# A graph network layer on one core: VectorE's normalisation of two node tiles moved into the middle of the pair before

## The chip, the cores and the metric

The kernel runs on 1 core of a Trainium2 chip. The metric is the device time of one execution in microseconds (us); the lower, the better. A core has five engines with instruction streams of their own: TensorE (PE in the profile; its weight loads are PEld), VectorE (DVE), ScalarE (ACT), GpSimd (POOL) and SyncE (SP, which here only issues DMAs). They meet at semaphores. Each takes its instructions in order, so a wait holds back all that stands behind it on its engine.

## What is computed

The reference is one layer on 6250 nodes of 256 features and 106250 edges of 64 features. Cut to what the change touches:

```python
xn = _layernorm(x, axis=-1)                       # (x - mean) / sqrt(var + eps)
x = x + gnn(xn, edges) + mix(xn)                  # messages over edges, GRU; linear attention
x = x + ffn(_layernorm(x))                        # routed experts
# of gnn: the node parts of edge_in @ W1.T, h @ W_hh.T
# of mix: q, k, v = split(xn @ Wqkv); q = softmax(q over 32 features of a head) * 32 ** -0.5
```

The edge messages need, for each node, its products with W1 and W_hh; the attention needs q, k and v of each node. All are products of xn with one weight each, and they are made in the node loop.

## The kernel before

It runs in stages, one after the other: `prepare`, `nodes`, `edges`, `gru`, `routing`, `experts`, `combine`. The change lies in `nodes`, in its first part, **the node loop**. The nodes are cut into 50 tiles (NT) of 128 rows; a tile is an array of 128 partitions x 256 floats (128 KB). The loop takes them in 25 pairs; i counts pairs, j = 0, 1 the tile in it, t = 2i + j. On VectorE and SyncE the loop body holds four pairs (u = 0 to 3), six bodies (FOUR) take 24 pairs, and the last pair stands behind the loop. On TensorE and ScalarE the body holds one pair.

What each engine does for a pair, in its own order:

- **SyncE** (`two_tiles`, L567 to L582), for j = 0 and then j = 1: perhaps an edge load (`load_edges`, L503, 320 KB in pieces of 256 bytes, into `ea`); waits for xn of tile t and stores it (L574); loads `xt` of tile t + 2 (L575); waits for v and stores q and v (L577, L578); waits for qs and stores it (L580); waits for gh and stores it (L582, 384 KB). The load of `xt[:, 1]` for the next pair (L575, j = 1) so stands behind the wait for `qs` of tile j = 0 and the stores of qs and gh.
- **VectorE** (`two_tiles`, L840 to L884): normalises both tiles (L846, `xn` from `xt`, the semaphores `xt_in`, `x_tr` and `xn_st` ahead of it), then for each j perhaps makes edge rows (`make_rows`, L510 to L515, which wait for the edge load), and then the work on the products of the tile, from L856 (`pf`, waits for TensorE's `mm_pq`) over L858, L860 (`qe`), L865 to L868, L871 (`gh`, waits for `mm_ga`), L873 (waits for `mm_gb`), L879 (waits for ScalarE's exponential) to L883 (`qs`). I call L856 to L883 of tile j the work of j.
- **TensorE**: transposes both tiles of xn (L662), then for each j the products (L672 with `fused_w`, four weight loads with 512 columns twice; L672 with `whhT`; L683 with `wk`).
- **ScalarE**: copies both transposes out of PSUM (L754, `xnT`), and for each j copies q and v (L759, L761), takes the exponential (L763), which waits for VectorE's L860, and copies k (L765). Each pair begins with a table load.
- **GpSimd**: the scatters of edge rows (L522), ten for each set of edge rows that VectorE has made; nothing of the node tiles.

Which pairs of a body have edge rows is written out by hand:

```python
NODE_STEPS = ((0, 1), (2,), (3, 4), (5,))     # u = 0 and u = 2: at j = 0 and j = 1; u = 1 and u = 3: at j = 0 alone
...
if j < len(steps):
    make_rows(v, steps[j] % 2, turn + steps[j] // 2)
```

The last pair has them at both j. All of the stages behind the node loop start from its end: maximum of k, context, output of the attention, then the edges.

Of the kernel before, what the change touches and what calls it, by code (L numbers as in the profile page):

```python
# [47 lines left out]
FOUR = NT // 8  # L48
NODE_STEPS = ((0, 1), (2,), (3, 4), (5,))
T_NODE = EARLY // 2  # L50
T_TAIL = T_NODE + 3 * FOUR
# [390 lines left out]
def nodes(nc, s, a):  # L442

    with ExitStack() as ctx:
# [60 lines left out]
        def make_rows(v, h, turn):  # L505

            v.wait_ge(ea_in[h], 16 * turn + 16)
            v.wait_ge(scattered[h], 16 * STEP * (turn + 1))
            cols = ds((2 * turn + h) * STEP, STEP)
            v.tensor_copy(ea[:, h, :, ED:2 * ED].bitcast(F32R), ea[:, h, :, 0:ED]).then_inc(high_made, 1)  # L510
            v.tensor_copy(ea[:, h, :, AT_DST:AT_ROW].bitcast(I32).rearrange("p a b -> p (a b)"), s.dst_i[:, cols])
            v.tensor_copy(ea[:, h, :, AT_ROW:EW].rearrange("p a b -> p (a b)"), s.rowl[:, cols])
            v.tensor_copy(slot_i[:, h, :], s.pos[:, cols])
            v.wait_ge(high_made, 2 * turn + h + 1)
            v.tensor_tensor(ea[:, h, :, 0:ED].bitcast(F32R), ea[:, h, :, 0:ED], ea[:, h, :, ED:2 * ED], ALU.subtract).then_inc(meta, 1)  # L515
# [9 lines left out]
        with nc.Block() as block:  # L525
# [272 lines left out]
            def _(v):  # L798
# [38 lines left out]
                v.sem_inc(qs_ok, 2)  # L837
                base = ch.n

                def two_tiles(i, turn, steps):  # L840
                    for j in range(2):
                        t = 2 * i + j
                        v.wait_ge(xt_in[j], 16 * i + 16)
                        v.wait_ge(x_tr, t + 1)
                        v.wait_ge(xn_st[j], 16 * i + 16)
                        v.tensor_scalar(xn[:, j, :], xt[:, j, :], s.mean[:, ds(t, 1)], s.rstd[:, ds(t, 1)],  # L846
                                        ALU.subtract, ALU.mult).then_inc(xn_ok, 1)
                    for j in range(2):
                        t = 2 * i + j
                        if j < len(steps):  # L850
                            make_rows(v, steps[j] % 2, turn + steps[j] // 2)
                        ch.n = base + t * 8
                        o = t * 2 * H

                        v.wait_ge(mm_pq, t + 1)
                        ch.then(v.tensor_tensor(pf[:, :], s.bank[2][:, 0:H], s.b1b[:, :], ALU.add))  # L856
                        q_ps = s.bank[2][:, H:2 * H].rearrange("p (h e) -> p h e", e=DH)
                        ch.then(v.tensor_reduce(qred[:, 0, :], q_ps, AX.X, ALU.max))  # L858
                        v.wait_ge(qs_ok, t + 2)
                        v.tensor_tensor(qe[:, :].rearrange("p (h e) -> p h e", e=DH), q_ps,  # L860
                                        qred[:, 0, :].unsqueeze(2).to_broadcast([P, HEADS, DH]), ALU.subtract).then_inc(qsub, 1)
                        v.wait_ge(qsub, t + 1)
                        v.sem_inc(fr_pq, 1)

                        ch.then(v.tensor_copy(s.big_p[:, ds(o, H)], pf[:, :]))  # L865
                        ch.then(v.tensor_tensor(pf[:, :], pf[:, :], s.big_p[:, ds(o, H)], ALU.subtract))
                        ch.then(v.tensor_copy(s.big_p[:, ds(o + H, H)], pf[:, :]))
                        v.tensor_tensor(s.p3[:, ds(t * H, H)], pf[:, :], s.big_p[:, ds(o + H, H)], ALU.subtract)  # L868
                        v.wait_ge(gh_st[j], 16 * i + 16)
                        v.wait_ge(mm_ga, t + 1)  # L870
                        v.tensor_tensor(gh[:, j, 0:512], s.bank[4][:, :], s.bhhb[:, 0:512], ALU.add).then_inc(fr_ga, 1)  # L871
                        v.wait_ge(mm_gb, t + 1)
                        v.tensor_tensor(gh[:, j, 512:H3], s.bank[5][:, 0:H], s.bhhb[:, 512:H3], ALU.add).then_inc(fr_gb, 1)  # L873
                        v.wait_ge(fr_gb, t + 2)
                        v.sem_inc(gh_ok, 1)

                        v.wait_ge(qexp, t + 2)
                        qe_v = qe[:, :].rearrange("p (h e) -> p h e", e=DH)
                        ch.then(v.tensor_reduce(qred[:, 1, :], qe_v, AX.X, ALU.add))  # L879
                        ch.then(v.reciprocal(qred[:, 1, :], qred[:, 1, :]))  # L880
                        ch.then(v.tensor_scalar(qred[:, 1, :], qred[:, 1, :], DH ** -0.5, None, ALU.mult))
                        v.wait_ge(qs_st[j], 16 * i + 16)
                        v.tensor_tensor(qs[:, j, :].rearrange("p (h e) -> p h e", e=DH), qe_v,  # L883
                                        qred[:, 1, :].unsqueeze(2).to_broadcast([P, HEADS, DH]), ALU.mult).then_inc(qs_ok, 1)  # L884

                with v.Fori(0, FOUR) as k:
                    for u in range(4):
                        two_tiles(4 * k + u, T_NODE + 3 * k, NODE_STEPS[u])
                two_tiles(4 * FOUR, T_TAIL, (0, 1))
                ch.n = base + NT * 8  # L890

                v.wait_ge(k_ok, NT + 1)
# [13 lines left out]
                for m in range(2):  # L906
                    ch.then(v.reciprocal(den[:, m:m + 1], s.bank[2 + m][:, P:P + 1]))
                    ch.then(v.tensor_scalar(cx[:, m, :], s.bank[2 + m][:, 0:P], den[:, m:m + 1], None, ALU.mult))
                    last = v.tensor_tensor(cx[:, m, :], cx[:, m, :], blockmask[:, :], ALU.mult)
# [1151 lines left out]
```

## Time and profile before

| what | value |
|---|---|
| time, median of 3 runs (lowest to highest) | 3538.37 us (3530.35 to 3539.54) |
| time of the profiled execution | 3539.48 us |
| its span on the core | 3537.7 us |
| mean granted clock of TensorE | 0.815 of full speed |
| busy: PE, PEld | 2429.7 us (69%), 1794.6 us (51%) |
| busy: DVE, ACT, POOL | 2034.7 us (58%), 1196.9 us (34%), 1944.2 us (55%) |
| node loop | 407.2 to 1020 us of the span |

The busy share is a mean over stages with different limits. A row of the timeline gives the start in us, the duration in us, engine, line, operation, output and inputs, the number of instructions merged, and in brackets how long the engine had been idle before and what ended that. SPq is SyncE's queue: its row is the issue of a DMA, not the transfer. "DMA to landing" is the time from the issue of a transfer to the release of who waits for it.

### The profile page before, as it was taken

To read this page: it belongs to the slowest core of one execution; us is meant where nothing else is said; L and a number is where in the kernel's file an instruction comes from. 1 tells how busy PE (TensorE), PEld (TensorE's weight loads), DVE (VectorE), ACT (ScalarE), POOL (GpSimd) and SP (SyncE) were. 2 spreads that over 40 slices of the span, in tenths; PEclk is the share of its full clock that TensorE was granted. 3 is DMA by queue.
4 is the path that set the end of the run, shared out by engine and by line. 5 is a ranking of instruction groups with operands and counts; after the bars stand their busy time and mean duration, and the time that the engine had idled before them with its cause. 6 is when DMAs were issued, how large, how long until landed. Compare 5 with 4: busy or idle time off the path is not lost. (4 is left out here: it accounts for less than half of the span.)

```text
span 3537.7 us, 57188 instructions
## 1 busy us (share of the span) xinstructions
PE 2429.7 (69%) x12745; PEld 1794.6 (51%) x12746; DVE 2034.7 (58%) x4856; ACT 1196.9 (34%) x2703; POOL 1944.2 (55%) x1922
## 2 busy tenths in 40 slices
PE   2000267677753555599999999999899970998880
PEld 1000134343332433488888888888744460777770
DVE  8755655555541244466666666666566644555554
ACT  1000012111122343244444444444356520655540
POOL 1388666565567577677777777777600005222215
PEclk7555587787765556799999999999999955999995
DMA  5321244444443455355555555555644422222215
GB/s 190 108 62 58 83 148 150 146 148 142 144 130 111 121 167 173 108 158 155 155 159 158 159 155 156 159 158 159 132 116 133 131 91 87 82 65 88 74 37 151
DMA packets 438545, 451.76 MB, mean 128 GB/s; under 512 B 153193, under 2 KB 375199, under 8 KB 437297
## 3 DMA queue, kind: packets, MB, share of 16 engines
q1 hardware_dynamic: 361335, 255.29, 24.3%
q0 software_dynamic: 77136, 195.69, 19.1%
q14 instruction: 53, 0.43, 0.0%
q8 instruction: 21, 0.34, 0.0%
HBM read 309.72 MB, written 152.03 MB: 131 GB/s over the span
## 5 line engine op out<-in xcount | busy, mean ns | idle before, releaser
L522 POOL DMA_INDIRECT sorted_d<-ea,slot_i x830 | 870.0, 1048 | 427.3 <-issue 233.7
L1024 POOL DMA_INDIRECT qg<-q_tab,eb x880 | 847.0, 962 | 291.9 <-issue 229.1
L1156 DVE TENSOR_TENSOR big_s<-big_s,bank 128x257 f32 x880 | 368.7, 419 | 267.9 <-PE bank L1063 253.3
L1108 ACT ACTIVATE r_full<-hq 128x512 f32<-128x512 f32 x440 | 277.8, 631 | 608.5 <-DVE hq L1149 608.5
L1063 PE MATMUL bank<-r_full,onehots 128*128 128x257 f32 x1760 | 457.7, 382 | 0.9 <-ACT r_full L1108 0.9
L1053 PE MATMUL bank<-big_p,ohT 128*128 x1760 | 347.3, 279 | 0.0
L662 PE MATMUL bank<-ident,xn 128*128 128x128 f32 x100 | 25.2, 395 | 464.1 <-DVE xn L846 464.1
L1050 PE MATMUL bank<-w1c_high,eaT 128*128 128x256 f32 x880 | 321.8, 366 | 0.0
L1063 PEld LDWEIGHTS bank<-r_full,onehots 128*128 128x128 f32 x1760 | 302.6, 192 | 30.4 <-ACT r_full L1108 1.6
L1149 DVE TENSOR_TENSOR hq<-bank,qg 128x512 f32<-128x512 f32 x440 | 301.0, 684 | 16.1 <-DMA qg<-q_tab,eb 10.2
L1040 PE MATMUL bank<-ident_r,onehots 128*128 128x128 f32 x880 | 247.8, 346 | 89.4 <-DVE onehots L1141 85.3
L510 DVE CAST ea<-ea 128x640 fp32r<-128x640 f32 x83 | 42.5, 511 | 456.3 <-DMA ea<-in_edge_attr 452.5
L672 PE MATMUL bank<-fused_w,xnT 128*128 128x512 f32 x400 | 247.5, 777 | 35.6 <-ACT xnT L754 35.6
L662 PEld LDWEIGHTS bank<-ident,xn 128*128 128x128 f32 x100 | 15.0, 186 | 471.2 <-issue 469.8
L1051 PE MATMUL bank<-w1c_low,eaT 128*128 128x256 f32 x880 | 246.6, 280 | 0.0
L1055 PE MATMUL bank<-p,ohT 128*128 x880 | 240.9, 274 | 0.0
L1141 DVE TENSOR_TENSOR onehots<-iota_f,eb 128x256 fp32r<-128x256 f32 x440 | 184.2, 419 | 86.6 <-DMA eb<-sorted_d 83.9
L1041 PE MATMUL bank<-ident,eb 128*128 128x128 f32 x880 | 201.1, 280 | 0.0
L1040 PEld LDWEIGHTS bank<-ident_r,onehots 128*128 128x128 f32 x880 | 125.3, 142 | 137.4 <-ACT eaT L1103 59.6
L1853 POOL DMA_DIRECT2D y_d<-y x64 | 34.9, 549 | 279.4 <-DVE y L1824 279.2
L672 PEld LDWEIGHTS bank<-fused_w,xnT 128*128 128x128 f32 x400 | 96.4, 254 | 155.1 <-issue 110.6
L1050 PEld LDWEIGHTS bank<-w1c_high,eaT 128*128 128x128 f32 x880 | 169.7, 193 | 5.2
(293 smaller groups left out, 5282.4 us busy)
## 6 DMA issues: line engine op xcount, KB each, us to landing
eb<-sorted_d SPq DMA_DIRECT2D x110, 520.0 KB, 4.4
ea<-in_edge_attr SPq DMA_DIRECT2D x83, 320.0 KB, 3.7
gh_d<-gh SPq DMA_DIRECT2D x50, 384.0 KB
ght<-gh_d SPq DMA_DIRECT2D x50, 384.0 KB, 3.1
incoming<-in_L_ffn_w SPq DMA_DIRECT2D x16, 1024.0 KB, 5.2
qg<-q_tab,eb POOLq DMA_INDIRECT x880
sorted_d<-ea,slot_i POOLq DMA_INDIRECT x830
xt<-x_pad SPq DMA_DIRECT2D x102, 128.0 KB
```

Of the source, the lines that this page charges most:

```text
L522: g.indirect_dma_start(out=s.sorted_d, out_offset=OFF(ap=slot_i[:, h, j:j + 1], axis=0), in_=ea[:, h, j, :], in_offset=None).then_inc(scat ...
L672: last = nc.tensor.matmul(s.bank[bank][:, 0:right.shape[2]], xnT[:, j, c, :], right[:, c, :], start=c == 0, stop=c == 1)
L1024: g.indirect_dma_start(out=qg[:, q, j, :], out_offset=None, in_=s.q_tab, in_offset=OFF(ap=eb[:, c, n % LOAD, j, AT_DST:AT_ROW].bitcast(I32 ...
L1040: nc.tensor.transpose(bank[:, (2 + j) * P:(3 + j) * P].bitcast(F32R), onehots[:, n, j, :], ident_r[:, :])
L1050: nc.tensor.matmul(into, eaT[:, q, j, :], w1c_high[:, :], start=True, stop=False)
L1051: nc.tensor.matmul(into, eaT[:, q, j, :], w1c_low[:, :], start=False, stop=False)
L1053: nc.tensor.matmul(into, ohT[:, q, j, :], s.big_p[:, ds(block_of[j] * 2 * H + part * H, H)], start=False, stop=False)
L1055: last = nc.tensor.matmul(into, ohT[:, q, j, :], s.p3[:, ds(block_of[j] * H, H)], start=False, stop=True)
L1063: last = nc.tensor.matmul(s.bank[S_BANKS[n % 2][j]][:, 0:SW], onehots[:, n, j, :].bitcast(F32), r_full[:, n % 4, j, :], start=True, stop=True)
L1108: nc.scalar.activation(r_full[:, n % 4, :, 0:H], hq[:, n % 4, :, :], ACT.Relu).then_inc(r_ok, 1)
L1149: v.tensor_tensor(hq[:, n % 4, :, :].rearrange("p j f -> p (j f)"), s.bank[2 + b][:, :], qg[:, q, :, :].rearrange("p j f -> p (j f)"), ALU ...
L1156: v.tensor_tensor(rows, rows, s.bank[S_BANKS[n % 2][j]][:, 0:SW], ALU.add).then_inc(s_ok, 1)
```

## The change

VectorE's two normalisations leave `two_tiles` and become a function `normed(i)`. It is called once ahead of the loop for the first pair, and then, for pair i + 1, inside pair i, after the work of j = 0 and ahead of the edge rows and the work of j = 1. The last pair calls it for none. The other engines' programs are the same, and so are the waits that the normalisations carry.

```diff
-                def two_tiles(i, turn, steps):
+                def normed(i):
+
                     for j in range(2):
                         t = 2 * i + j
                         v.wait_ge(xt_in[j], 16 * i + 16)
                         v.wait_ge(x_tr, t + 1)
                         v.wait_ge(xn_st[j], 16 * i + 16)
                         v.tensor_scalar(xn[:, j, :], xt[:, j, :], s.mean[:, ds(t, 1)], s.rstd[:, ds(t, 1)],
                                         ALU.subtract, ALU.mult).then_inc(xn_ok, 1)
+
+                def two_tiles(i, turn, steps, last):
                     for j in range(2):
...
                                         qred[:, 1, :].unsqueeze(2).to_broadcast([P, HEADS, DH]), ALU.mult).then_inc(qs_ok, 1)
-
+                        if j == 0 and not last:
+                            normed(i + 1)
+
+                normed(0)
                 with v.Fori(0, FOUR) as k:
                     for u in range(4):
-                        two_tiles(4 * k + u, T_NODE + 3 * k, NODE_STEPS[u])
-                two_tiles(4 * FOUR, T_TAIL, (0, 1))
+                        two_tiles(4 * k + u, T_NODE + 3 * k, NODE_STEPS[u], False)
+                two_tiles(4 * FOUR, T_TAIL, (0, 1), True)
```

## Rows read from the trace of the kernel before

**Rows 1.** Windows, third body: us, busy (xcount) by engine, granted clock, DMA share, GB/s

```profile
600.80:699.50 98.70, 71.75 (x208) 38.47 (x208) 52.09 (x142) 19.16 (x44) 58.59 (x60) 0.78 0.47 146
```

**Rows 2.** Waits in the node loop: us in total, times, longest us

```profile
DVE ea L510 <- DMA ea<-in_edge_attr: 169.6, 37, 5.8
POOL sorted_d L522 <- DVE ea L515: 147.8, 32, 10.7
...
DVE pf L856 <- PE bank L672: 29.9, 23, 4.8
DVE gh L871 <- PE bank L672: 17.5, 23, 1.3
```

**Rows 3.** Timeline of DVE, third body, pair u = 0 into u = 1

```profile
600.87 0.73 DVE L846 TENSOR_SCALAR xn<-xt,mean,rstd 128x256 f32<-128x256 f32 x2 [3.08 <-issue]
...
607.73 0.42 DVE L856 TENSOR_TENSOR pf<-bank,b1b 128x256 f32<-128x256 f32 x1 [3.20 <-PE bank L672]
...
614.53 0.43 DVE L883 TENSOR_TENSOR qs<-qe,qred 128x256 f32<-128x256 f32 x1
620.64 0.50 DVE L510 CAST ea<-ea 128x640 fp32r<-128x640 f32 x1 [5.69 <-DMA ea<-in_edge_attr]
...
622.01 0.41 DVE L856 TENSOR_TENSOR pf<-bank,b1b 128x256 f32<-128x256 f32 x1
...
627.46 0.42 DVE L883 TENSOR_TENSOR qs<-qe,qred 128x256 f32<-128x256 f32 x1
627.88 0.73 DVE L846 TENSOR_SCALAR xn<-xt,mean,rstd 128x256 f32<-128x256 f32 x2
633.95 0.53 DVE L510 CAST ea<-ea 128x640 fp32r<-128x640 f32 x1 [5.33 <-DMA ea<-in_edge_attr]
```

**Rows 4.** Timeline of SP's queue, the same pair, behind the work of j = 0

```profile
616.05 0.41 SPq L503 DMA_DIRECT2D ea<-in_edge_attr  x1
...
617.47 0.35 SPq L575 DMA_DIRECT2D xt<-x_pad  x1
```

**Rows 5.** Timeline of ACT and PE between pair u = 0 and u = 1

```profile
623.47 0.42 ACT L763 ACTIVATE qe<-qe 128x256 f32<-128x256 f32 x1 [5.37 <-DVE qe L860]
...
623.79 0.35 ACT L765 COPY big_s<-bank 128x256 f32 x1
...
629.21 1.28 ACT L754 ACT_TABLE_LOAD   x1 [5.07 <-PE bank L662]
...
630.51 0.65 ACT L754 COPY xnT<-bank 128x256 f32<-128x256 f32 x2
...
630.93 6.61 PE L672 MATMUL bank<-fused_w,xnT 128*128 128x512 f32 x8 [1.39 <-ACT xnT L754]
```

**Rows 6.** Timeline of DVE, third body, pair u = 1

```profile
635.41 0.41 DVE L856 TENSOR_TENSOR pf<-bank,b1b 128x256 f32<-128x256 f32 x1
...
641.71 0.42 DVE L883 TENSOR_TENSOR qs<-qe,qred 128x256 f32<-128x256 f32 x1
642.77 0.42 DVE L856 TENSOR_TENSOR pf<-bank,b1b 128x256 f32<-128x256 f32 x1 [0.64 <-PE bank L672]
...
648.76 0.42 DVE L883 TENSOR_TENSOR qs<-qe,qred 128x256 f32<-128x256 f32 x1
```

**Rows 7.** Timeline of SP's queue, pair u = 1, behind the work of j = 0

```profile
643.78 0.35 SPq L575 DMA_DIRECT2D xt<-x_pad  x1
```

**Rows 8.** Source line L597, loads of 128 KB while scatters run (context part)

```profile
DMA to landing us min/median/max: 2.4/2.9/3.6
```

**Rows 9.** Source line L619, loads of 128 KB in the attention's output part

```profile
DMA to landing us min/median/max: 2.0/3.0/3.5
```

**Rows 10.** Timeline of SP, DVE and PE, context part: an edge load, then two loads

```profile
1050.90 1.37 SPq L597 DMA_DIRECT2D gh<-v_d  x2
...
1054.09 0.49 DVE L510 CAST ea<-ea 128x640 fp32r<-128x640 f32 x1 [17.60 <-DMA ea<-in_edge_attr]
...
1054.60 2.09 PE L707 MATMUL bank<-gh,vt 128*128 128x129 f32 x8 [7.99 <-DMA gh<-v_d]
```

## The prediction

> **What bounds the kernel now.** I read the windows first, to see how long a body of the loop takes: four pairs in 98.7 us, with no engine busy throughout (TensorE 71.75, GpSimd 58.59, VectorE 52.09 us, as the columns stand) [rows 1]. So a chain of waits sets the pace, and the waits of the loop tell which. VectorE loses 169.6 us in 37 waits for the edge load, and only 29.9 us at L856 and 17.5 us at L871 for TensorE's products; GpSimd is starved by VectorE for 147.8 us, so the scatters don't set the pace [rows 2].
>
> The timeline of one pair shows the chain. The work of j = 0 runs from 607.73 to 614.96 (7.23 us). Only then does SyncE, which waits for qs ahead of its next edge load, store and load on, and the load lands at 620.64, 5.68 us after that end. The work of j = 1 takes 5.87 us (622.01 to 627.88), and the next edge load lands 6.07 us later, at 633.95 [rows 3]. The two normalisations, 0.73 us, lie inside these 6.07 us: behind them VectorE still stands idle for 5.33 us. The late products of TensorE cost 3.20 us here at L856, since TensorE starts on a pair only when VectorE has entered it, at the first pair of a body after 3.08 us of VectorE's own loop start [rows 3]. In pair u = 1 the work of j = 0 takes 6.72 us, the gap to j = 1, which has no edge load, is 0.64 us, and the work of j = 1 takes 6.41 us (642.77 to 649.18) [rows 6]. Pair u = 2 repeats u = 0 without the wait of 3.20 us, u = 3 repeats u = 1, and the bodies are alike.
>
> **What the change gives.** The 50 normalisations themselves stay, at the same length. Nothing is gained by their leaving the head of a pair: the edge load of j = 0, issued only after qs of the pair before, hides them there, and it lands no sooner. What comes sooner are TensorE's products. ScalarE stands in between: it is in order, and xnT of the next pair has its place behind the exponential and the copy of k of j = 1, which end at 624.14. Then come the table load (1.28 us) and the copies, and TensorE starts its products 0.42 us after the first copy's start: 624.14 + 1.28 + 0.42 = about 625.8 in place of 630.93 [rows 5]. VectorE can't begin the work of j = 0 before 635.41 [rows 6]. So a lead of 5 us appears against waits of 3.20 us and less, and I take all waits for products at j = 0 as gone, those at L871 too; works that have no such wait take 5.87 us [rows 3]. Per body: u = 0: 3.20 + (7.23 - 5.87) = 4.56; u = 2: 1.36; u = 1: (6.72 - 5.87) + (6.41 - 5.87) = 1.39; u = 3 the same; together 8.70 us. Six bodies give 52.2, less 4.56 for the first pair of all, which gets no lead, plus 1.36 for the last pair: **49 us**. The list of waits holds 29.9 + 17.5 = 47.4 us for the same thing, of which 4.8 us (its longest, the first pair) stay and 12 x 0.64 = 7.7 us belong to the gaps priced below, so 35 us is the low end [rows 2, 6].
>
> **What the change costs.** VectorE now normalises tile j = 1 of the next pair ahead of the work of j = 1, and waits there for `xt[:, 1]`. That load stands on SyncE behind the wait for qs of j = 0, the stores of qs (128 KB) and gh (384 KB), where there is one an edge load, and the store of xn. Queued behind the waiting instruction on VectorE are the edge rows and the whole work of j = 1, and behind these SyncE's next edge load: the chain itself. The other two waits (`x_tr`, `xn_st`) cost nothing: the transposes are long done, and the store of xn is issued ahead of the load. Nor does normalising tile j = 0, 0.41 us inside the wait for the other.
>
> *Pairs u = 1 and u = 3 (12 of them).* The work of j = 0 ends at 642.13, the load is issued at 643.78, 1.65 us later [rows 6, 7]. How long it takes no row shows, as nobody waits for it now. Loads of the same 128 KB beside scatters take 2.4 to 3.6 us, median 2.9 [rows 8]; here 512 KB of stores have gone out just ahead, so I take 3.3 us, between that median and the 3.7 us of such a load right behind an edge load (1050.90 to 1054.60) [rows 10]. VectorE then starts the work of j = 1 at 1.65 + 3.3 + 0.41 = 5.36 us behind the end of j = 0, in place of 0.64: 4.7 us each, 56.6 us. Low end: 2.0 us, the shortest landing [rows 9], gives 3.4 us each, 41 us. High end: landing at 5.68 us behind the end of j = 0, as the edge load does in rows 3 with 320 KB more to move, gives 5.45 us each, 65 us.
>
> *Pairs u = 0 and u = 2 (12 of them).* The edge load already holds VectorE until 620.64; it is issued at 616.05, `xt` at 617.47 [rows 3, 4]. A load issued right behind an edge load landed 0.51 us after it (1054.60 against 1054.09) [rows 10]. This one is issued 1.42 us behind, so I take 0.8 us, plus the normalisation of 0.41: 1.2 us each, 14.4 us. Low end nothing (it lands first), high end 1.24 + 0.41 = 1.65 us each, 20 us. The last pair normalises nothing.
>
> **The sum:** 56.6 + 14.4 - 49 = +22 us. The profiled execution took 3539.48 us (its span 3537.7), 1.1 us above the median of the runs, so the forecast is 3561.5 by it and **3560 us** by the median. What follows the loop starts from its end and shifts whole. GpSimd doesn't take over: it is busy for 58.59 of 98.7 us and starved by VectorE [rows 1, 2]. TensorE's clock (0.78 granted in this body [rows 1], so between its two levels of 1.2 and 2.4 GHz) doesn't decide while TensorE has that lead.
>
> The row on landings (2.0 to 3.5 us, [rows 9]) has a rule beside it. The Trainium skill, "DMA: Bandwidth & Descriptors", section on the anatomy of one DMA, gives some 2.0 us fixed plus the bytes over 436 GB/s, stated for GpSimd's path; an estimate from it is 2.3 us for this load, by which the 12 pairs would cost 45 us in place of 56.6 and the sum would be +10 us.
>
> **The rivals.**
> (a) *A dear load.* `xt[:, 1]` is counted as landed only after the stores ahead of it. For it: edge loads beside such stores land late (5.68 us after the work [rows 3]); against it: loads beside scatters alone take 2.9 us [rows 8]. All at the high ends: 65 + 20 - 49 = +36 us, 3574 us. The Trainium skill, same page, section on queues, rings and completion order, says that a DMA's increment of its semaphore lands only after every earlier write of that DMA engine; by that rule (a) would hold.
> (b) *A wash.* The load takes 2.4 us [rows 8]: 12 x (1.65 + 2.4 + 0.41 - 0.64) = 46, and 5 us for the other pairs (0.4 each), less 49: +2 us, 3540 us. The change moves the wait without a gain.
> (c) *Faster, by SyncE's queue.* Products that come 5 us earlier let q and v be stored earlier, so the queue is emptier when the loads behind j = 0 go out. Then `xt` lands at 2.0 us and ahead of the edge loads (41 + 0 - 49 = -8), and the twelve edge loads of j = 1 land 0.5 us sooner, the spread between median and longest of such landings [rows 9] (-6): -14 us, 3524 us. It decides only where landings stay under some 2.3 us (49 + 6 - 10.6 = 44.4 us, or 3.7 for each of the 12 pairs); that all would be near the shortest speaks against it.
> (d) *The early xn isn't used.* If ScalarE's place for xnT didn't let TensorE start early, the 49 us stay and only the costs come: +71 us, 3609 us. The copies' inputs are all there at 624.14 [rows 5], so hardly.
>
> **How the numbers follow.** The forecast, slower by 11 to 30 us, 0.47; (a) 0.22; (b) 0.21; (c) 0.07; (d) 0.03. About 0.3% (10.6 us) is what a measurement of this kernel can tell from no change. The range takes in (b) and (a) with part of the low gain of 35 us: 3540 to 3583. It leaves out (c), (d) and the dear load with the low gain. Faster by over 0.3%: 0.07; within 0.3%: 0.21; slower: 0.72.
>
> **What would show it.** In the profile after: DVE L846 in two, the second with an idle time of some 4.5 us (u = 1, 3) ended by a DMA into xt, and 50 - 2 = 48 such tiles inside the bodies; the gap from L883 to L856 in u = 1 at about 5.4 us; L510 of u = 0, j = 1 some 1.2 us later against the end of j = 0; the waits of L856 and L871 nearly gone but for the first pair; L510 at j = 0 still about 6 us behind the end of j = 1; a body of some 101 us in place of 98.7. The prediction is wrong if the second normalisation hardly waits, if edge loads land at other distances, or if the works of j = 0 stay at 7 us.

## The result, and the profile after

The changed kernel takes 3561.78 us, the median of 4 runs (3557.98 to 3564.75); the kernel before takes 3538.44 us beside it (4 runs). The ratio is 1.007, with a 95% interval of 1.0053 to 1.0088: slower by 0.7%, 23 us. The profiled execution has a span of 3560.4 us, 22.7 us more than before (3537.7).

First the window of the third body of four pairs, from its first edge rows to those of the next body: us, busy (xcount) of PE, PEld, DVE, ACT and POOL, granted clock, DMA share, GB/s.

```profile
617.70:720.10 102.40, 68.82 (x209) 36.96 (x208) 50.46 (x142) 19.19 (x44) 59.12 (x60) 0.83 0.45 140
```

The body takes 102.4 us in place of 98.7 [rows 1], and no engine is busier than it was by more than 0.6 us. So the difference is in the waits. Those of the node loop (407 to 1044 us of the span) in the changed kernel; us in total, times, longest us:

```profile
POOL sorted_d L522 <- DVE ea L515: 174.0, 31, 12.0
DVE ea L510 <- DMA ea<-in_edge_attr: 138.2, 25, 6.5
DVE xn L847 <- DMA xt<-x_pad: 118.9, 23, 6.6
...
DVE xn L847 <- PE bank L662: 5.8, 1, 5.8
...
DVE pf L859 <- PE bank L672: 4.8, 1, 4.8
...
DVE gh L874 <- PE bank L672: 0.2, 1, 0.2
```

Against [rows 2], both waits for TensorE's products are gone but for the first pair (29.9 us to 4.8, 17.5 us to 0.2), and a new one of 118.9 us stands there: the second normalisation waits for `xt`. Twelve of the 37 waits for the edge load have vanished behind it. The place of each wait is seen in the timeline of VectorE, third body, pairs u = 0 and u = 1 (start, duration, instruction, idle time before and what ended it):

```profile
617.73 0.49 DVE L510 CAST ea<-ea 128x640 fp32r<-128x640 f32 x1 [6.42 <-DMA ea<-in_edge_attr]
...
619.10 0.42 DVE L859 TENSOR_TENSOR pf<-bank,b1b 128x256 f32<-128x256 f32 x1
...
625.04 0.43 DVE L886 TENSOR_TENSOR qs<-qe,qred 128x256 f32<-128x256 f32 x1
625.45 0.41 DVE L847 TENSOR_SCALAR xn<-xt,mean,rstd 128x256 f32<-128x256 f32 x1
631.99 0.41 DVE L847 TENSOR_SCALAR xn<-xt,mean,rstd 128x256 f32<-128x256 f32 x1 [6.13 <-DMA xt<-x_pad]
632.32 0.57 DVE L510 CAST ea<-ea 128x640 fp32r<-128x640 f32 x1
...
639.22 0.43 DVE L886 TENSOR_TENSOR qs<-qe,qred 128x256 f32<-128x256 f32 x1
645.42 0.49 DVE L510 CAST ea<-ea 128x640 fp32r<-128x640 f32 x1 [5.77 <-DMA ea<-in_edge_attr]
646.78 0.42 DVE L859 TENSOR_TENSOR pf<-bank,b1b 128x256 f32<-128x256 f32 x1
...
652.15 0.43 DVE L886 TENSOR_TENSOR qs<-qe,qred 128x256 f32<-128x256 f32 x1
652.57 0.41 DVE L847 TENSOR_SCALAR xn<-xt,mean,rstd 128x256 f32<-128x256 f32 x1
657.15 0.41 DVE L847 TENSOR_SCALAR xn<-xt,mean,rstd 128x256 f32<-128x256 f32 x1 [4.17 <-DMA xt<-x_pad]
657.48 0.42 DVE L859 TENSOR_TENSOR pf<-bank,b1b 128x256 f32<-128x256 f32 x1
```

In u = 1 the work of j = 0 ends at 652.57 and that of j = 1 starts at 657.48: a gap of 4.91 us, where rows 6 show 0.64. In u = 0 the edge load, which had ended the idle time 5.68 us behind the work [rows 3], no longer ends a wait: VectorE waits for `xt` instead, and L510 starts at 632.32, 6.85 us behind it. The work of j = 0 in u = 1 now takes 5.79 us in place of 6.72, and at the head of the body it follows its edge rows at once. And the queue of SyncE in pair u = 1, which shows why `xt` is late:

```profile
652.61 0.33 SPq L580 DMA_DIRECT2D qs_d<-qs  x1
653.13 0.33 SPq L582 DMA_DIRECT2D gh_d<-gh  x1
653.71 0.33 SPq L574 DMA_DIRECT2D xn_d<-xn  x1
654.24 0.35 SPq L575 DMA_DIRECT2D xt<-x_pad  x1
```

SyncE sends the load 1.67 us after the end of the work of j = 0, for whose qs it waited, and VectorE starts on it 2.9 us later (654.24 to 657.15). The view of this one load, with the measure of rows 8, has it land after 2.6 us:

```profile
DMA to landing us min/median/max: 2.6/2.6/2.6
```

Taken over all 50 works of the loop, from the starts and ends in the timeline of VectorE, the difference splits so (us):

| stretch of VectorE's time | before | after | difference |
|---|---|---|---|
| gap j = 0 to j = 1, u = 1 and 3 (12) | 8.4 | 59.6 | +51.2 |
| gap j = 0 to edge rows of j = 1, u = 0 and 2 (12) | 66.5 | 84.1 | +17.6 |
| from edge rows to work, without the very first | 69.8 | 51.9 | -17.9 |
| the works, L856 to L883 before, L859 to L886 after (50) | 325.5 | 297.5 | -28.0 |
| gap j = 1 to the edge rows of the next pair (24) | 130.1 | 132.9 | +2.8 |

With the last pair's gap (-0.25) that is +25.4 us. The loop began 0.6 us earlier, and all that follows it took 2515.7 us in place of 2517.8: 22.7 us in the span.

### The profile page after: what moved, and what is told of

Read it like the earlier page. It is cut to its first block and busy times, and to the rows that moved or that the text cites. A ratio compares the mean times of both kernels' runs of the same rounds, so it can differ in the third digit from the quotient of the medians.

```text
span 3560.4 us, 57200 instructions
## 1 busy us (share of the span) xinstructions
PE 2412.1 (68%) x12745; PEld 1784.0 (50%) x12746; DVE 2028.6 (57%) x4856; ACT 1196.9 (34%) x2703; POOL 1942.3 (55%) x1922
## 5 line engine op out<-in xcount | busy, mean ns | idle before, releaser
L672 PE MATMUL bank<-fused_w,xnT 128*128 128x512 f32 x400 | 234.4, 740 | 126.5 <-ACT xnT L754 93.2
L510 DVE CAST ea<-ea 128x640 fp32r<-128x640 f32 x83 | 42.3, 510 | 426.8 <-DMA ea<-in_edge_attr 423.1
```

The source lines that it names most:

```text
L672: last = nc.tensor.matmul(s.bank[bank][:, 0:right.shape[2]], xnT[:, j, c, :], right[:, c, :], start=c == 0, stop=c == 1)
```

## The experiments

All are compared with the kernel before, run on the same chip. The theory: the loss is the wait in the middle for what SyncE sends only after its own wait for qs of j = 0; the gain is TensorE's lead.

**1. xn stored and xt loaded at the head of the pair** (SyncE alone is changed):

```diff
+                    load_edges(sp, steps[0] % 2, turn + steps[0] // 2)
                     for j in range(2):
                         t = 2 * i + j
-                        if j < len(steps):
+                        sp.wait_ge(xn_ok, t + 3)
+                        sp.dma_start(s.xn_d[ds(t, 1)].rearrange("t p f -> p (t f)"), xn[:, j, :]).then_inc(xn_st[j], 16)
+                        sp.dma_start(xt[:, j, :], s.x_pad[ds(t + 2, 1)].rearrange("t p f -> p (t f)")).then_inc(xt_in[j], 16)
+                    for j in range(2):
+                        t = 2 * i + j
+                        if j == 1 and len(steps) > 1:
                             load_edges(sp, steps[j] % 2, turn + steps[j] // 2)
                         one = ds(t, 1)
-                        sp.wait_ge(xn_ok, t + 3)
-                        sp.dma_start(s.xn_d[one].rearrange("t p f -> p (t f)"), xn[:, j, :]).then_inc(xn_st[j], 16)
-                        sp.dma_start(xt[:, j, :], s.x_pad[ds(t + 2, 1)].rearrange("t p f -> p (t f)")).then_inc(xt_in[j], 16)
```

> The changed kernel, but SyncE stores both xn and loads both xt at the head of a pair, ahead of its wait for qs of tile j = 0. My theory (the changed kernel's loss is the wait of its second normalisation for xt, whose load stands behind that wait on SyncE: some 51 us in pairs u = 1, 3 and 17 in u = 0, 2; its gain is the lead of TensorE, some 46 us): the second normalisation no longer waits, the gap from j = 0 to j = 1 in u = 1, 3 falls from 4.9 to 0.8 us, and the time is 3490 to 3502 us, so some 40 us under the kernel before and 65 under the changed one. Rival 1 (the place in the middle costs by itself, whatever xt does; the lead is worth little): 3550 us or more. Rival 2 (the load of xt is slow because the stores of qs and gh and the edge load share its queue, not because it is issued late): this order takes that away as well, so it gives the same as my theory; a landing over 4 us in this order would be its mark.

Measured: 3498.01 us, ratio 0.9904 (0.9886 to 0.9922). Both normalisations run as one, with no wait between them:

```profile
604.68 0.43 DVE L889 TENSOR_TENSOR qs<-qe,qred 128x256 f32<-128x256 f32 x1
605.10 0.93 DVE L850 TENSOR_SCALAR xn<-xt,mean,rstd 128x256 f32<-128x256 f32 x2
610.46 0.50 DVE L510 CAST ea<-ea 128x640 fp32r<-128x640 f32 x1 [4.42 <-DMA ea<-in_edge_attr]
```

The gap in u = 1, 3 is 0.66 us, and the 118.9 us are gone. The theory's time and mark hold; rival 1 falls: the place in the middle costs nothing by itself. Rival 2 can't be told apart by this run, as nobody waits for `xt` in it any more. What speaks against it is the changed kernel itself: in u = 1, 3 the load lands 2.5 to 2.7 us after its issue, no later than loads beside scatters alone do (2.4 to 3.6 us [rows 8]). This kernel beats the one before by 1%.

**2. The same order of SyncE, in the kernel before.**

> The kernel before with the same order on SyncE as in e1_xt_early (both xn stores and xt loads at the head of a pair). My theory: nothing waits for xt there and TensorE has no lead, so 3538 us, within 6. Rival 3 (the order on SyncE is worth something by itself, as the edge load of j = 1 then has an emptier queue): 3526 us or less, and the wait for the edge load of j = 1 in u = 0, 2 under 5.2 us in place of 5.6.

Measured: 3532.1 us, ratio 0.9995 (0.9982 to 1.0008). No difference, so the gain of run 1 isn't SyncE's new order but what the order lets VectorE's new order do. The waits for the edge load of j = 1 stay at 5.2 to 6.1 us; rival 3 falls.

**3. Only tile j = 0 in the middle:**

```diff
-                def normed(i):
-                    for j in range(2):
+                def normed(i, js):
+                    for j in js:
...
                 def two_tiles(i, turn, steps, last):
+                    normed(i, (1,))
                     for j in range(2):
...
-                            normed(i + 1)
+                            normed(i + 1, (0,))
...
-                normed(0)
+                normed(0, (0,))
```

> The changed kernel, but only tile j = 0 of the next pair is normalised in the middle; tile j = 1 at the head of its pair, as before. My theory: no wait for xt is left in the middle, and TensorE, which transposes both tiles ahead of its products, has no lead either, so both terms are gone together: 3538 us, within 6. Rival 1 (the place in the middle costs by itself): half of the loss stays, 3550 us. If the lead came from tile j = 0 alone: 3500 us.

Measured: 3494.15 us, ratio 0.9885 (0.9867 to 0.9902). My expectation missed, by 44 us; the last of its cases, 3500 us, is the one that came: the lead is there with tile j = 0 alone. ScalarE and TensorE of this kernel, from the end of pair u = 0 into u = 1 (two views of the timeline), show how:

```profile
611.65 0.42 ACT L763 ACTIVATE qe<-qe 128x256 f32<-128x256 f32 x1 [5.09 <-DVE qe L864]
...
612.34 1.28 ACT L754 ACT_TABLE_LOAD   x1
613.64 0.37 ACT L754 COPY xnT<-bank 128x256 f32<-128x256 f32 x1
617.32 0.37 ACT L754 COPY xnT<-bank 128x256 f32<-128x256 f32 x1 [3.31 <-PE bank L662]
```

```profile
609.05 0.38 PE L662 MATMUL bank<-ident,xn 128*128 128x128 f32 x2
616.52 0.68 PE L662 MATMUL bank<-ident,xn 128*128 128x128 f32 x2 [7.09 <-DVE xn L847]
617.00 5.99 PE L672 MATMUL bank<-fused_w,xnT 128*128 128x512 f32 x8
```

The products of j = 0 wait for the xnT of their own tile, not of both. That copy, and the table load ahead of it, are done before VectorE comes to the next pair; once the transposes of j = 1 have gone, the products follow at once (617.00, 1.0 us behind the start of VectorE's normalisation at 615.99). In the kernel before they follow 3.05 us behind it (627.88 to 630.93 [rows 3, 5]). A lead of 2 us is nearly enough, as most waits for products were of 1 us or less: L860 and L875 wait for TensorE's products 7.2 us in all.

**4. x read where it lies.** The copy of x in SBUF (`x1_all`) feeds the normalisation, and the loads of xt are left out of the loop:

```diff
-                        v.wait_ge(xt_in[j], 16 * i + 16)
-                        v.tensor_scalar(xn[:, j, :], xt[:, j, :], s.mean[:, ds(t, 1)], s.rstd[:, ds(t, 1)],
+                        v.tensor_scalar(xn[:, j, :], s.x1_all[:, ds(t * H, H)], s.mean[:, ds(t, 1)], s.rstd[:, ds(t, 1)],
...
-                        sp.dma_start(xt[:, j, :], s.x_pad[ds(t + 2, 1)].rearrange("t p f -> p (t f)")).then_inc(xt_in[j], 16)
...
```

> The changed kernel, but the normalisations read x from the copy that lies in SBUF already (x1_all, whose tile t is overwritten only by the work of tile t), and the 50 loads of xt in the node loop are gone. My theory: as e1_xt_early, 3488 to 3502 us, since the wait is gone with what it waited for. Rival 1: 3550 us or more. Rival 2 (traffic in the queue): under e1_xt_early by over 5 us, since 6.4 MB of loads are gone.

Measured: 3547.69 us, ratio 1.0043 (1.0026 to 1.0061). Missed, by some 50 us. Rival 1's number (3550 us or more) is nearly met, but the waits of this kernel tell another cause:

```profile
DVE ea L510 <- DMA ea<-in_edge_attr: 135.9, 25, 6.0
DVE xn L844 <- DMA xn_d<-xn: 106.2, 23, 6.0
```

With the load gone, VectorE waits nearly as long for the store of xn of tile j = 1 (`xn_st`), which has to leave the buffer first and stands at the same place in SyncE's queue. 106.2 us in place of 118.9: the load was only the last of two.

**5. Run 4 with the stores of xn at the head of the pair** (the order of SyncE of run 1).

> e4_x_resident with SyncE's two stores of xn moved to the head of the pair, ahead of its wait for qs of j = 0. In e4 the second normalisation still waited in the middle, for the store of xn (106.2 us, 23 times). My theory now: what it costs is everything of tile j = 1 that stands behind SyncE's wait for qs, the store of xn as well as the load of xt. So here that wait is gone and the time is 3485 to 3500 us, as e1_xt_early (3498). Rival (reading x in place or the place in the middle costs by itself): it stays at e4's 3548 us.

Measured: 3499.4 us, ratio 0.9889 (0.9872 to 0.9906). The wait is gone, and leaving out 6.4 MB of loads gives nothing over run 1 (3498.01). So the cost is of the place in SyncE's queue, for whatever tile j = 1 needs from it.

**6 and 7. Tile j = 1 in the middle in two of the four pairs.** The lists say which tiles a pair normalises at its head and, for the next, in its middle; this is run 6, and run 7 swaps the roles of the pairs:

```diff
+                    normed(i, head)
                     for j in range(2):
...
-                        if j == 0 and not last:
-                            normed(i + 1)
+                        if j == 0:
+                            normed(i + 1, mid)
...
+                HEADS_J, MIDS_J = ((1,), (), (1,), ()), ((0, 1), (0,), (0, 1), (0,))
...
```

> The changed kernel, but tile j = 1 is normalised in the middle only in pairs u = 0 and u = 2, where an edge load holds VectorE anyway, and at the head of the next pair elsewhere; tile j = 0 always in the middle. My theory: of the cost of the two kinds of pair (4.3 us in u = 1, 3 and 1.5 us in u = 0, 2) only the second is left: 3494 (e3_only_j0) + 12 x 1.5 = 3512 us, within 5. Rival (the cost is one of the whole chain, and doesn't split by pairs): over 3525 us or under 3500.

> The counterpart of e8_j1_mid_u02: tile j = 1 is normalised in the middle only in pairs u = 1 and u = 3, where nothing else holds VectorE. My theory: 3494 (e3_only_j0) + 12 x 4.6 (a gap of 4.93 in place of 0.33 us) = 3549 us, within 6, so slower than the kernel before although the lead of TensorE stays. Rival (the two kinds of pair cost alike): some 3530 us.

Measured: 3512.39 us (0.9918, 0.9905 to 0.9932) with the wait in u = 0, 2 alone, and 3550.08 us (1.0032, 1.002 to 1.0043) in u = 1, 3 alone. So the two kinds of pair cost 18 and 56 us over run 3 by the medians, 12 and 52 us by the ratios (0.0033 and 0.0147 of 3538 us; the kernel before ran some us apart beside them). The parts add: 0.9885 + 0.0033 + 0.0147 = 1.0065, where the changed kernel has 1.007. The wait for xt in each:

```profile
DVE xn L847 <- DMA xt<-x_pad: 76.1, 12, 6.5
```

```profile
DVE xn L847 <- DMA xt<-x_pad: 45.9, 11, 4.2
```

The first is run 6, the second run 7. The longer wait (76.1 us) costs the 12 to 18 us, the shorter one (45.9 us) the 52 to 56 us. In u = 0, 2 VectorE would have waited for the edge load there anyway. The gaps behind the work of j = 0 say it directly: the twelve in u = 0, 2, up to the edge rows of j = 1, take 85.2 us in run 6 and 68.1 in run 3 (+17.1); the twelve in u = 1, 3, up to the work of j = 1, take 60.0 us in run 7 and 4.1 in run 3 (+55.9).

**8 and 9. The edge load taken out of the chain.** SyncE sends the edge load of the next place ahead of its wait for qs; in run 3's kernel (8) and in the kernel before (9):

```diff
-                        if j < len(steps):
-                            load_edges(sp, steps[j] % 2, turn + steps[j] // 2)
...
                         sp.dma_start(s.v_d[one].rearrange("t p f -> p (t f)"), vt[:, j, :]).then_inc(qv_st[j], 16)
+                        if j == 0 and len(steps) > 1:
+                            load_edges(sp, steps[1] % 2, turn + steps[1] // 2)
+                        if j == 1 and after is not None:
+                            load_edges(sp, after % 2, turn + after // 2)
                         sp.wait_ge(qs_ok, t + 3)
...
```

> e3_only_j0 with SyncE's edge loads issued ahead of its wait for qs, for the next place that makes edge rows, in place of behind the stores that follow it. My theory (the chain of the loop is end of a work, SyncE, edge load, next work: some 5.5 us, 37 times): the waits at L510 shrink, and the loop is bound by GpSimd's scatters (12.65 us for each set, 37 sets, some 475 us in place of 569): 3400 to 3430 us. Rival (the two buffers of edge rows are still being scattered, so the load can't leave earlier): 3480 us or more.

> The kernel before with the edge loads early, as in e9. My theory: with the edge load out of the chain, both normalisations and the start of TensorE at the head of a pair are on it, with all that the lead would hide (some 5 to 8 us for each pair): 25 to 60 us slower than e9, so 3430 to 3490 us. Rival (GpSimd's scatters bound both): within 10 us of e9.

Measured: 3406.32 us (0.9623, 0.9608 to 0.9637) and 3464.9 us (0.979, 0.9775 to 0.9805). Both as expected: the chain from the end of a work over SyncE and the edge load to the next work did set the pace. In run 8 the loop takes 483 us, and GpSimd hardly waits for edge rows any more: its scatters (364.5 us) and the short gaps between them (106.6 us) fill 471 of these 483 us. What its scatters wait for there (first fence) and in the changed kernel (second):

```profile
  issue: 106.6, 350
  DVE ea L515: 20.0, 20
```

```profile
  DVE ea L515: 174.0, 31
  issue: 104.5, 342
```

In run 9 the late start of TensorE, which the chain hides in part before, comes out: VectorE waits for products at the first instruction of the work (`pf`) for 111.0 us, 37 times, where it was 29.9 us before [rows 2], and run 8 is 59 us faster. Run 8 is the fastest kernel of the study, 3.8% under the one before and 4.4% under the changed one.

**10 and 11. Both tiles in the middle, with the edge loads early:** the changed kernel (10), and run 1's (11).

> The changed kernel with the edge loads early, as in e9. My theory: the wait for xt in the middle is now in all pairs alike, with no edge load that hides it; a pair takes 2 x 5.87 us of work, some 5 us of that wait, 2.1 us of edge rows and 1 us of gap, so 500 us for the loop against 483 in e9: 3410 to 3440 us. Rival (GpSimd's scatters hide it): 3406 us, as e9, within 6.

> The changed kernel with xn stores and xt loads at the head of a pair on SyncE (e1) and the edge loads early (e9): both normalisations in the middle, nothing waits for xt. My theory: the scatters bound it as they do e9 (12.65 us for each of 37 sets), so 3395 to 3412 us. Rival (e9 is still held by the start of TensorE's products, 22.6 us from edge rows to work at u = 0): 3390 us or less.

Measured: 3436.55 us (0.9708, 0.9693 to 0.9723) and 3414.13 us (0.9645, 0.963 to 0.966). In run 10 the wait for xt stands in all pairs, 102.1 us in 24 times, and costs 30 us against run 8, so the scatters don't hide it. Run 11 came out 2 us above the upper end given; that it should beat run 8, with both xn early, is not seen: one early tile is enough there too.

## Why the prediction was right

The forecast was 3560 us (3540 to 3583) and slower with a chance of 0.72; 3561.78 us was measured. The mechanism is the one forecast, but that the total fell so near is in part luck: the terms missed by 3 to 5 us each, in both directions, the loop grew by 25.4 us where 22 was added up, and 2.7 us came back outside of it, for a cause that was not looked for. The body was to take some 101 us (the prediction's own terms give 101.8); it took 102.4. Point by point:

- **The bound** (end of a work, SyncE, edge load, next work): held, by runs 8 and 9.
- **What the change gives**, 49 us: 17.9 + 28.0 = 46 us by the table. The works of j = 0 take 5.8 to 5.9 us in u = 1 to 3, near the 5.87 taken, but 6.4 in u = 0 of the bodies behind the first. TensorE's start at 637.63 is 7.8 us ahead of the edge rows of its pair (645.42), where it was 3.0 us ahead before; a lead of 4.8 us against 5 forecast, so rival (d), that the early xn isn't used, falls. The rows, of PE and ACT of the changed kernel:

```profile
637.63 6.56 PE L672 MATMUL bank<-fused_w,xnT 128*128 128x512 f32 x8 [4.66 <-ACT xnT L754]
```

```profile
635.22 0.42 ACT L763 ACTIVATE qe<-qe 128x256 f32<-128x256 f32 x1 [10.00 <-DVE qe L863]
635.54 0.35 ACT L765 COPY big_s<-bank 128x256 f32 x1
635.91 1.28 ACT L754 ACT_TABLE_LOAD   x1
637.20 0.65 ACT L754 COPY xnT<-bank 128x256 f32<-128x256 f32 x2
```

- **What it costs in u = 1, 3**, 56.6 us: 51.2 us. The 3.3 us for the load was the term mis-sized. By the measure of [rows 8] it landed after 2.5 to 2.7 us in all twelve, under their median of 2.9, so the stores ahead of it added nothing to be seen. VectorE started 0.3 us behind the landing, which the sum had not counted (why is not shown): 2.9 us from the issue in place of 3.3. The 3.3 lay between that median and the 3.7 us of a load right behind an edge load [rows 10], but in u = 1, 3 there is no edge load ahead. The estimate from the Trainium skill (2.3 us, "DMA: Bandwidth & Descriptors", anatomy of one DMA) came out low beside the landing of 2.6 us: its +10 us for the sum is 13 us under what was measured. Rival (a), the dear load, would have had it land at 5.68 us behind the work; VectorE started on it at 4.6. (The edge load of rows 3, from which (a) is built, moves 320 KB where this one moves 128, so 192 KB more and not 320.) The rule on completion order that the prediction takes from the Trainium skill for (a) made no difference that can be seen here, with a landing after 2.6 us; whether it holds is not tested. Rival (b), a wash, was near in its landing (2.4 us); what it lacked were the 0.3 us behind it and most of the cost in u = 0, 2 (5 us where 17.6 were measured). Rival (c) needed landings under some 2.3 us, and the shortest that VectorE waited for was 2.5.
- **What it costs in u = 0, 2**, 14.4 us: 17.6 us, 1.47 us each in place of 1.2 and under the high end of 1.65 (whose 1.24 us stands in the prediction without its working). In the pair shown VectorE started 3.85 us after the load's issue (628.14 to 631.99), with the edge load sent ahead of it; in the eleven pairs where VectorE waited for it, 3.7 to 4.0 us. So it is here, and not in u = 1, 3, that a load takes as long as the 3.7 us of [rows 10].
- **"The store of xn costs nothing"** was right of the sum and wrong of the reason. It costs nothing only beside the load of xt, which lands later; without that load it costs nearly as much (run 4). Two things stood behind SyncE's wait, and I had priced one and waved the other through.
- **The edge load of j = 0 "lands no sooner"**, nothing: +2.8 us. At the head of the third body it now lands 6.42 us behind the work, 1.1 us later than before. The loss lies at the heads of the second to fourth bodies (0.9 to 1.1 us each); at the last three there is none to speak of. The cause was not tried.
- **The change as one edit.** I priced both normalisations together, and expected run 3 to show no lead. The gain belongs to tile j = 0 and the cost to tile j = 1; the sum came out right all the same, as it was made over the whole.

## What to carry to other kernels

When work is moved ahead in one engine's order, look at where its inputs, and the stores that free its buffers, stand in the order of the engine that issues the DMAs. A load that was long done at the old place may be queued at the new one behind a wait for the very work just ended; here moving it, with the store of the same buffer, turned +0.7% into -1%. Split a moved block into its items, and price each wait by what its engine would have waited for anyway: of two waits for the same load, the one of 76 us cost under 20 us and the one of 46 us over 50.

## What was not expected of the hardware

Nothing in its rates. TensorE's granted clock in the node loop was 0.79 in the kernel before, 0.84 in the changed one and 0.91 in run 8. In the changed one it is higher although TensorE is busy for a smaller share of the loop (428.1 of 637.0 us, before 443.4 of 612.8); why was not tried. The changed kernel is slower with the higher clock, as TensorE doesn't set the pace of this loop.
